# The second unit of the first attention stacked in the second attention's buffers

## The chip, the cores and the metric

The kernel runs on one core of a Trainium2 chip. A core has five engines with queues of their own: TensorE (PE) multiplies matrices into eight PSUM banks, VectorE (DVE), ScalarE (ACT) and GpSimd (POOL) work on what lies in SBUF and PSUM (POOL not on PSUM), and SyncE (SP) issues most of the DMAs; ACT issues a few. The queues run in program order and wait for each other by semaphores. The metric is the device time of one launch in microseconds.

## The reference: one decoder layer

The input is x (64 sequences of 64 tokens, 128 channels) and a context tensor of the same shape. Three blocks follow each other, each with a residual and a layer norm:

```python
x = _layernorm(x + _L0_attn_ref(x, w_qkv, w_out))           # self-attention, 16 heads of 8
x = _layernorm(x + _L0_xattn_ref(x, ctx_1024, ctx_1024, ...))  # query, key, value projections with
                                                            # bias, rotary positions, causal window
x = _layernorm(x + _L0_ffn_ref(x, ...))                     # router, top 2 of 8 experts + a shared one
```

An attention computes q, k, v = x·W, scores = q·k per head (for the second attention with rotated q and k and with a mask), the maximum and sum of exp over the keys, the context = probs·v and its output projection.

## The kernel before, in words

The 4096 tokens are 8 groups of 512. A *unit* is one attention for one group: ("A", n) is the first attention of group n, ("B", n) the second. `UNITS` is A0 A1 A2 B0 A3 B1 A4 B2 A5 B3 A6 B4 A7 B5 B6 B7. Every engine walks through the same *slots*: in slot s, u = unit(s) has its transposed scores (`t_scores`), exponentials (`exps`), context and output projection done; v = unit(s+1) has its scores done, of which DVE takes the negated maxima (`maxima`, `tensor_reduce`), and PE and ACT turn and send them; w = unit(s+2) is projected, split into a high and a low fp16 part, and spilled to scratch in HBM. The unit before u, if it is an A, is turned for the B of the same group, and the experts run on groups whose B is done. The order inside a slot is written out by hand in a function `slot(s)` for each engine; there is no planner.

Scores of several heads in one matmul need operands in *stacks*: `q_rows` and `k_rows` (rows: one DMA, `stack_rows`) and `q_block` and `k_block` (block diagonal, the rest zero: a DMA for each head in a stack, `stack_blocks`). They are read back from scratch with another order of rows. The stacks for the scores are q_rows and k_block, those for the transposed scores q_block and k_rows; q_block also gets a row of maxima. There is one set of these four buffers for A (4 heads in a stack, 96 rows from partition 0) and one for B (2 heads, 48 rows from partition 64, and the masks in partitions 0 to 63). So the stacks of one A unit can be written only when the A unit before it has read them.

What stands once at the start: POOL zeroes the A buffers, then those of B (`clear`, a memset of 32-bit words); DVE copies the masks into the four B buffers (`place_masks`, L1186) between slot -1 and slot 0. In slots 0 and 1 the keys' blocks of A1 and A2 are sent from ACT (`send_key_blocks`, L823), and the maxima of A1 and A2 too (`send_maxima`, L829).

In slot 1 PE projects the values of A2 and of B0 one after the other before the output projection of A1 (`project_v`, L504 to L506; `out_project`, L636); in the other slots there is one values' projection. `logits` of the router stands in the last of a slot's four steps (t = 3). The layer norms are on POOL: `norm_rows` gets 1/std by a power (L407), subtracts the mean (L408) and multiplies (L412). `rope_sum_and_lo` on POOL (L396, L400) adds the two rotated halves of B's keys and queries.

Of the kernel before, what the change touches and what calls it, by code (L numbers as in the profile page):

```python
# [101 lines left out]
def decoder_layer(nc, x, x_t, ctx_t, weights, router, row_consts, v_biases, biases, c_ident, c_masks,  # L104
                  c_den_ones, c_spread, out):
    ctx = ExitStack()
    with ctx:
# [79 lines left out]


# [21 lines left out]
        zeroed, cleared = per_attention("zeroed"), sem("cleared")  # L210
# [39 lines left out]
        def _(sp):  # L250
# [17 lines left out]
            def stack_rows(a, n, part):  # L268
# [4 lines left out]
                sp.dma_start(rows[a][first:first + 3 * DH * n_r], src).then_inc(done[a], 16)  # L273

            def stack_blocks(a, n, part):
# [4 lines left out]
                for r in range(n_r):  # L280
                    sp.dma_start(blocks[a][first + r:first + 3 * DH * n_r:n_r, r], src[r]).then_inc(done[a], 16)
# [11 lines left out]
            def stack_for_t(a, n, part):  # L293

                if n > 0:
                    sp.wait_ge(t_written[a], 8 * n)
# [6 lines left out]
            def free_scratch(a, n):  # L303
                if n > 1:
                    sp.wait_ge(scores_stacked[a], STACK[a] * (n - 1))
                    sp.wait_ge(t_stacked[a], STACK[a] * (n - 1))

            def maxima(a, n):
                sp.wait_ge(max_t_ready[a], n + 1)
                if n > 0:  # L310
                    sp.wait_ge(t_written[a], 8 * n)
                row = q_block[a][MAX_ROW[a]:MAX_ROW[a] + 1].rearrange("p r g t -> p (r g) t")
                sp.dma_start(row, neg_max_t[a][:]).then_inc(max_stacked[a], 16)

            def slot(s):
# [5 lines left out]
                if w:  # L321
# [5 lines left out]
                    else:  # L327
                        spill(a, n, "k")
                        if n == 0:
                            sp.wait_ge(zeroed[a], ZERO_FILLS[a])  # L330
                            sp.wait_ge(cleared, CLEARED)
                        stack_for_scores(a, n, "k")
                        spill(a, n, "q")
                if v and (s == -1 or (u and u[0] == v[0])):
                    stack_for_t(*v, "q")
                    stack_for_t(*v, "k")
                if w and a == "A":
                    if n == 0:
                        sp.wait_ge(zeroed[a], ZERO_FILLS[a])
                    stack_for_scores(a, n, "q")  # L340
                    if n not in BY_SCALAR:
                        stack_for_scores(a, n, "k")
                if v and not (v[0] == "A" and v[1] in BY_SCALAR):
# [3 lines left out]
                if w and s > -2 and not (v and v[0] == a):  # L347
                    stack_for_t(a, n, "q")
# [36 lines left out]
        def _(pool):  # L385
# [17 lines left out]
            def norm_rows(n, j, source, dst):  # L403
# [3 lines left out]
                pool.tensor_tensor(rstd[j][:], veps[:], half_neg[:], ALU.pow).then_inc(rstd_ready[j], 1)  # L407
                pool.tensor_tensor(source, source, mean_var[j][:, :, 0:1].to_broadcast([P, TILES, D]),  # L408
# [897 lines left out]
```

## Time and profile before

| | us |
|---|---|
| median of 3 runs | 441.73 |
| the three runs | 438.55, 441.73, 442.14 |
| the profiled execution | 438.69 |
| span in its trace | 436.7 |

| engine | busy us | share of the span |
|---|---|---|
| PE matmul | 373.0 | 85% |
| PE weight load | 277.7 | 64% |
| DVE | 335.2 | 77% |
| ACT | 222.3 | 51% |
| POOL | 172.7 | 40% |

Busy times are of one execution. The span counts from the first to the last instruction; the device time of the same execution is 2.0 us longer. The page also divides the span into 40 slices of 10.9 us: PE is busy at nine tenths or more from the 14th slice to the 34th, and much less in the first eight. The trace's times are from the start of the span. Slot 0 begins at 26.5 us, slot 1 at 54.7, slot 2 at 76.7, slot 3 at 95.3.

### The profile page before, as it was taken

To read this page: it belongs to the slowest core of one execution; us is meant where nothing else is said; L and a number is where in the kernel's file an instruction comes from. 1 tells how busy PE (TensorE), PEld (TensorE's weight loads), DVE (VectorE), ACT (ScalarE), POOL (GpSimd) and SP (SyncE) were. 2 spreads that over 40 slices of the span, in tenths; PEclk is the share of its full clock that TensorE was granted. 3 is DMA by queue.
4 is the path that set the end of the run, shared out by engine and by line. 5 is a ranking of instruction groups with operands and counts; after the bars stand their busy time and mean duration, and the time that the engine had idled before them with its cause. 6 is when DMAs were issued, how large, how long until landed. Compare 5 with 4: busy or idle time off the path is not lost.

```text
span 436.7 us, 15845 instructions
## 1 busy us (share of the span) xinstructions
PE 373.0 (85%) x6628; PEld 277.7 (64%) x6628; DVE 335.2 (77%) x934; ACT 222.3 (51%) x400; POOL 172.7 (40%) x167
## 2 busy tenths in 40 slices
PE   3445887778779999999999999999989999897891
PEld 1113756556557677768777777777767788675671
DVE  5599473767557869986998789968998699498883
ACT  3313245535345566556765657574645576715430
POOL 8494172608310714272245424453536150221122
PEclk9966998999889999999999999999999999999997
DMA  6682466944774168335833473339231804000001
GB/s 195 190 251 96 118 232 171 194 128 129 136 191 118 39 139 202 92 109 140 168 104 119 127 149 104 114 113 148 85 99 46 176 19 87 4 2 0 26 1 48
DMA packets 26582, 50.33 MB, mean 115 GB/s; under 512 B 3984, under 2 KB 17296, under 8 KB 24976
## 3 DMA queue, kind: packets, MB, share of 16 engines
q1 hardware_dynamic: 26160, 48.51, 43.5%
q8 instruction: 52, 0.85, 0.9%
q10 hardware_dynamic: 352, 0.82, 0.6%
q14 instruction: 18, 0.15, 0.1%
HBM read 34.37 MB, written 14.68 MB: 112 GB/s over the span
## 4 chain that ended last, share of the span: by engine, by line
PE 50%; DVE 30%; POOL 5%; DMA 5%; issue 5%; ACT 2%; SPq 2%; POOLq 0%; DVEq 0%; ACTq 0%
PE bank L668 10%; PE bank L559 10%; DVE moe L1114 6%; PE bank L605 6%; PE bank L615 5%; PE bank L636 4%; PE bank L495 4%; PE bank L497 3%; PE bank L496 3%; DVE neg_maxB L1002 3%; DMA q_rowsB<-scratch_qB 3%; DVE inv_den L1009 2%; DVE stats L1025 2%; PE bank L550 2%; DVE roped L982 1%
## 5 line engine op out<-in xcount | busy, mean ns | idle before, releaser
L841 ACT ACTIVATE probs<-bank 128x512 f32<-128x512 f32 x128 | 69.5, 596 | 56.1 <-PE bank L559 54.9
L1114 DVE SCALAR_TENSOR_TENSOR moe<-bank,gate,moe 128x128 f32<-128x128 f32 x256 | 71.9, 343 | 12.7 <-PE bank L668 11.5
L668 PEld LDWEIGHTS bank<-w,act_h 128*128 128x128 f32 x576 | 72.2, 191 | 11.5 <-ACT act_h L861 5.1
L861 ACT ACTIVATE act_h<-bank 128x512 f32<-128x512 f32 x72 | 41.4, 591 | 72.2 <-PE bank L497 72.0
L668 PE MATMUL bank<-w,act_h 128*128 128x128 f32 x576 | 75.4, 278 | 2.9 <-ACT act_h L861 2.8
L1002 DVE TENSOR_REDUCE neg_maxA<-bank 128x8 f16<-128x512 f32 x64 | 40.3, 684 | 16.3 <-PE bank L559 16.3
L1002 DVE TENSOR_REDUCE neg_maxB<-bank 128x8 f16<-128x512 f32 x64 | 40.9, 689 | 10.6 <-PE bank L559 10.6
L615 PE MATMUL bank<-probs,den_ones 128*32 128x128 f32 x1024 | 41.2, 276 | 0.1
L405 POOL TENSOR_TENSOR veps<-mean_varA,eps 128x4 f32<-128x4 f32 x8 | 2.8, 345 | 84.1 <-DVE mean_varA L1028 84.1
L636 PE MATMUL bank<-wo,ctx_s 128*64 128x128 f32 x512 | 33.1, 284 | 2.4 <-DVE ctx_s L1018 2.4
L495 PE MATMUL bank<-x2t,w 128*128 128x512 f16 x84 | 33.0, 392 | 2.1 <-ACT v_blockA L806 1.4
L559 PE MATMUL bank<-k_blockA,q_rowsA 128*64 128x256 f16 x256 | 23.5, 291 | 12.7 <-DMA k_blockA<-scratch_kA 7.6
L496 PE MATMUL bank<-x2t,w 128*128 128x512 f16 x84 | 32.8, 391 | 0.0
L497 PE MATMUL bank<-x2t,w 128*128 128x512 f16 x84 | 32.8, 391 | 0.0
L854 ACT ACT_TABLE_LOAD x25 | 32.1, 1283 | 0.4
L636 PEld LDWEIGHTS bank<-wo,ctx_s 128*64 128x64 f32 x512 | 29.2, 143 | 4.8 <-DVE ctx_s L1018 3.2
L405 POOL TENSOR_TENSOR veps<-mean_varB,eps 128x4 f32<-128x4 f32 x8 | 1.6, 201 | 76.7 <-DVE mean_varB L1028 76.7
L559 PE MATMUL bank<-k_blockB,q_rowsB 128*64 128x128 f16 x512 | 22.8, 226 | 7.8 <-DMA q_rowsB<-scratch_qB 4.2
L615 PEld LDWEIGHTS bank<-probs,den_ones 128*32 128x32 f32 x1024 | 27.0, 112 | 0.4 <-issue 0.3
L559 PEld LDWEIGHTS bank<-k_blockA,q_rowsA 128*64 128x64 f16 x256 | 11.5, 113 | 21.7 <-DMA k_blockA<-scratch_kA 9.2
L559 PE MATMUL bank<-q_blockA,k_rowsA 128*64 128x256 f16 x256 | 21.7, 292 | 3.6 <-DMA q_blockA<-neg_max_tA 3.3
L559 PEld LDWEIGHTS bank<-k_blockB,q_rowsB 128*64 128x64 f16 x512 | 17.1, 112 | 11.9 <-issue 4.8
(171 smaller groups left out, 812.2 us busy)
## 6 DMA issues: line engine op xcount, KB each, us to landing
q_rowsA<-scratch_qA SPq DMA_DIRECT2D x8, 384.0 KB
q_blockA<-scratch_qA SPq DMA_DIRECT2D x32, 96.0 KB
k_rowsA<-scratch_kA SPq DMA_DIRECT2D x8, 384.0 KB
k_blockB<-scratch_kB SPq DMA_DIRECT2D x16, 192.0 KB
q_rowsB<-scratch_qB SPq DMA_DIRECT2D x8, 384.0 KB
q_blockB<-scratch_qB SPq DMA_DIRECT2D x16, 192.0 KB
k_rowsB<-scratch_kB SPq DMA_DIRECT2D x8, 384.0 KB
k_blockA<-scratch_kA SPq DMA_DIRECT2D x24, 96.0 KB
```

Of the source, the lines that this page charges most:

```text
L495: pe.matmul(dst, weights16[:, 0, slot, :], moving16[:, 0, :], start=True, stop=False)
L496: pe.matmul(dst, weights16[:, 0, slot, :], moving16[:, 1, :], start=False, stop=False)
L497: return pe.matmul(dst, weights16[:, 1, slot, :], moving16[:, 0, :], start=False, stop=True)
L559: mm = pe.matmul(dst[64 * b:64 * b + 64, gg * width:gg * width + width], rows[a][:, g, lo:lo + 64], blocks[a][:, :, g, lo:lo + 64], start= ...
L615: md = pe.matmul(y_bank[32 * c:32 * c + 32, 0:2 * S], den_ones[:, 2 * t + x, :], heads[:, c, x], start=(t == 0 and x == 0), stop=(t == TIL ...
L636: mm = pe.matmul(y_bank[64 * b:64 * b + 64, t * P:(t + 1) * P], ctx_s[:, t, i, :], wo[:, first + 2 * i + b, :], start=(i == 0), stop=(i == ...
L668: mm = pe.matmul(to[:, t * P:(t + 1) * P], source[:, t * P:(t + 1) * P], w2[:, e, :], start=True, stop=True)
L841: act.activation(probs[:, (TILES * s + t) % RING, half * 512:half * 512 + 512], place["t", a, n, t, half][:, :], ACT.Exp, scale=SCALE)\
L854: act.activation(warm[:, at:at + 1], half_neg[:, 0:1], function).then_inc(warm_written, 1)
L861: act.activation(act_h[:, index % 4, :], place["h", n, e][:, :], ACT.Silu, scale=1 / W_SCALE).then_inc(silu_ready, 1)
L1002: dve.tensor_reduce(neg_max[a][:, t, :].rearrange("p (r g) -> p g r", r=n_r)[:, n_g * half:n_g * half + n_g, :], place["scores", a, n, t, ...
L1114: ins = dve.scalar_tensor_tensor(out=moe[:, n % 2, t, :], in0=place["expert", n, e][:, t * P:(t + 1) * P], scalar=gate[:, n % 2, t, column ...
```

## The change

The unit A1 is a *guest*: its four stacks lie in B's buffers, in partitions 0 to 95 and seen with A's shape (`rows_of`, `blocks_of`), and semaphores of stacks count by the buffers' set (`home`) and no longer by the attention. So A0, A1, A2, B0, A3, ... alternate between the two sets from the first unit on. What follows from it in the code:

- POOL zeroes all of k_blockB, the spare rows of q_rowsB and k_rowsB, and q_blockB before slot -1's work; when A1 has been read, it zeroes the upper halves of k_blockB (in slot 0) and of q_blockB (in slot 1) a second time.
- DVE places the masks after A1 has been read: q_rowsB and two halves of k_blockB in slot 1, k_rowsB and two halves of q_blockB in slot 2, one copy after each of the maxima of t = 0, 1, 2.
- A0's q_block goes from ACT's queue in slot -1 and A0's k_rows earlier on SP's. A1's and A2's key blocks go from SP. Maxima of A0 and A1 go from ACT, those of A2 from SP.
- PE does `logits` at t = 2 in place of t = 3, and where two values' projections stand in a slot (slot 1 alone), the second comes after `out_project`.
- The last layer norm (of C, group 7) has its two big steps on DVE, in four `tensor_scalar` of 128x128, in place of two on POOL.

```diff
-ZERO_FILLS = {"A": 5, "B": 4}
-CLEARED = 5
-BY_SCALAR = (1, 2)
+ZERO_FILLS = 5
+GUEST_SCORES, GUEST_T, VALUES_CLEARED, KEYS_AGAIN, QUERIES_AGAIN = 2, 4, 5, 6, 7
+KEYS_BY_SCALAR, QUERIES_BY_SCALAR, MAXIMA_BY_SCALAR = (), (("A", 0),), (("A", 0), ("A", 1))
+GUEST = ("A", 1)
+def home(u):
+    return "B" if u == GUEST else u[0]
+def at_home_before(u):
+    i = UNITS.index(u)
+    return next((b for b in reversed(UNITS[:i]) if home(b) == home(u)), None)
+ROWS_BY_VECTOR = (("C", NG - 1),)
...
+        def rows_of(rows, u):
+            return rows["B"][:, 0:H // HEADS_IN["A"]] if u == GUEST else rows[u[0]][:]
+        def blocks_of(blocks, u):
+            if u == GUEST:
+                return blocks["B"][:].rearrange("p x (y g) t -> p (x y) g t", y=2)
+            return blocks[u[0]][:]
...
             def stack_for_scores(a, n, part):
-                if n > 0:
-                    sp.wait_ge(scores_written[a], 8 * n)
+                there = at_home_before((a, n))
+                if there:
+                    sp.wait_ge(scores_written[there[0]], 8 * there[1] + 8)
+                if (a, n) == GUEST:
+                    sp.wait_ge(cleared, GUEST_SCORES)
+                if (a, n) == ("B", 0):
+                    sp.wait_ge(cleared, KEYS_AGAIN)
...
                 pool.tensor_tensor(rstd[j][:], veps[:], half_neg[:], ALU.pow).then_inc(rstd_ready[j], 1)
+                if (j, n) in ROWS_BY_VECTOR:
+                    return
...
+                if s == 0:
+                    pool.wait_ge(cleared, VALUES_CLEARED)
+                    pool.wait_ge(in_split["B"], 1)
+                    pool.wait_ge(scores_written["A"], 16)
+                    clear(k_block["B"][S:P], cleared)
+                    pool.wait_ge(cleared, KEYS_AGAIN)
+                if s == 1:
+                    pool.wait_ge(cleared, KEYS_AGAIN)
+                    pool.wait_ge(split_ready["B"], 2)
+                    pool.wait_ge(t_written["A"], 16)
+                    clear(q_block["B"][S:P], cleared)
+                    pool.wait_ge(cleared, QUERIES_AGAIN)
...
             slot(-2)
+            clear(k_block["B"][:], cleared)
+            pool.wait_ge(cleared, 1)
+            clear(q_rows["B"][96:128], cleared)
+            pool.wait_ge(cleared, 2)
+            pool.memset(k_rows["B"][96:128], 1.0).then_inc(cleared, 1)
+            pool.wait_ge(cleared, 3)
             clear(q_block["B"][:], cleared)
             slot(-1)
             pool.wait_ge(in_split["A"], 3)
-            clear(k_block["B"][S:P], cleared)
-            pool.wait_ge(cleared, 2)
-            clear(q_rows["B"][96:128], cleared)
-            pool.wait_ge(cleared, 3)
-            pool.memset(k_rows["B"][96:128], 1.0).then_inc(cleared, 1)
...
-                for i in (s + 1, s + 2):
-                    if values_at(i) == s:
-                        project_v(*unit(i))
+                values = [unit(i) for i in (s + 1, s + 2) if values_at(i) == s]
+                for i in values[:1]:
+                    project_v(*i)
                 experts(s, 1)
                 experts(s, 2)
                 if u:
                     out_project(*u)
+                for i in values[1:]:
+                    project_v(*i)
...
+                    if t == 0 and v in QUERIES_BY_SCALAR:
+                        send_query_blocks(*v)
...
-                if v and v[0] == "A" and v[1] in BY_SCALAR:
-                    send_maxima("A", v[1])
-                if w and w[0] == "A" and w[1] in BY_SCALAR:
-                    send_key_blocks("A", w[1])
+                if v in MAXIMA_BY_SCALAR:
+                    send_maxima(*v)
...
+            def masks_in(s, part):
+                if s == 1:
+                    dve.wait_ge(scores_written["A"], 16)
+                    rows, blocks, kind = q_rows["B"], k_block["B"], 1
+                else:
+                    dve.wait_ge(t_written["A"], 16)
+                    rows, blocks, kind = k_rows["B"], q_block["B"], 2
+                if part == 0:
+                    place_masks(rows[0:S].rearrange("p c (b s) -> p (c b) s", s=S), 0)
+                else:
+                    place_masks(blocks[0:S, part - 1].rearrange("p x (b s) -> p (x b) s", s=S), kind)
...
-                    if t == 3 and before and before[0] == "B":
+                    if t == 2 and before and before[0] == "B":
                         router_logits(before[1])
...
+                    if s in (1, 2) and t < 3:
+                        masks_in(s, t)
...
-            place_masks(q_rows["B"][0:S].rearrange("p c (b s) -> p (c b) s", s=S), 0)
-            place_masks(k_block["B"][0:S].rearrange("p c x (b s) -> p (c x b) s", s=S), 1)
-            place_masks(k_rows["B"][0:S].rearrange("p c (b s) -> p (c b) s", s=S), 0)
-            dve.wait_ge(cleared, 1)
-            place_masks(q_block["B"][0:S].rearrange("p c x (b s) -> p (c x b) s", s=S), 2)
```

The order of instructions on DVE around slot 0, before (`w` is the low part of weights, `neg_maxA` the maxima of A0 and then of A1, COPY the masks):

```order
L1002 TENSOR_REDUCE neg_maxA<-bank 128x2x4 x6
L1181 SCALAR_TENSOR_TENSOR w<-roped,w 128x640
L1186 COPY q_rowsB<-masks 64x4096
L1186 COPY k_blockB<-masks 64x8192
L1186 COPY k_rowsB<-masks 64x4096
L1186 COPY q_blockB<-masks 64x8192
L969 SCALAR_TENSOR_TENSOR split_qA<-bank,split_qA 128x512
L1002 TENSOR_REDUCE neg_maxA<-bank 128x2x4 x2
```

The same engine in slot 1 of the changed kernel, from the rotated keys of B0 to the sums of A1:

```order
L1082 SCALAR_TENSOR_TENSOR roped<-bank,bias_s,rows 128x512 x2
L1102 TENSOR_REDUCE neg_maxA<-bank 128x2x4 x2
L1256 COPY q_rowsB<-masks 64x4096
L1102 TENSOR_REDUCE neg_maxA<-bank 128x2x4 x2
L1161 TENSOR_TENSOR x1t<-bank,x1t 128x512
L1256 COPY k_blockB<-masks 64x4096
L1102 TENSOR_REDUCE neg_maxA<-bank 128x2x4 x2
L1082 SCALAR_TENSOR_TENSOR roped<-bank,bias_s,rows 128x512 x2
L1256 COPY k_blockB<-masks 64x4096
L1102 TENSOR_REDUCE neg_maxA<-bank 128x2x4 x2
L1109 RECIPROCAL inv_den<-bank 128x128
L1111 CAST inv_hi<-inv_den 128x128
```

Four copies between slots have become six of 64x4096; slot 2 has the other three in the same way.

POOL in slot 1 of the changed kernel, from the norm of A0 (end of slot 0) to that of A1:

```order
L461 TENSOR_TENSOR resA<-resA,rstdA 128x512
L443 TENSOR_TENSOR rope_sum<-roped 128x512
L447 TENSOR_TENSOR split_kB<-rope_sum,split_kB 128x512
L437 TENSOR_TENSOR xt<-xt 128x512
L470 TENSOR_TENSOR x1b<-resA,v_bias 128x512
L443 TENSOR_TENSOR rope_sum<-roped 128x512
L447 TENSOR_TENSOR split_qB<-rope_sum,split_qB 128x512
L475 MEMSET q_blockB 64x4096
L452 TENSOR_TENSOR veps<-mean_varA,eps 128x4
```

The memset is new there, and all else stands as before; another one, of k_blockB, is new in slot 0 ahead of the norm of A0.

## Rows read from the trace of the kernel before

**Rows 1.** Stretches: length, busy of PE, PEld, DVE, ACT, POOL, granted clock, DMA share, GB/s.
```profile
26.50:41.00 14.50, 6.23 (x34) 2.37 (x34) 14.50 (x7) 3.34 (x6) 10.71 (x3) 0.59 0.54 168
```

**Rows 2.** Timeline of PE, slot 0: start, duration, instruction, [idle before, releaser].
```profile
34.60 1.06 PE L559 MATMUL bank<-k_blockA,q_rowsA 128*64 128x256 f16 x8 [2.31 <-DMA k_blockA<-scratch_kA]
...
40.71 0.41 PE L559 MATMUL bank<-k_blockA,q_rowsA 128*64 128x256 f16 x4 [2.67 <-DVE neg_maxA L1002]
...
46.48 0.71 PE L559 MATMUL bank<-k_blockA,q_rowsA 128*64 128x256 f16 x8
```

**Rows 3.** Timeline of DVE, slot 0: a copy of masks, and inv_hi of A0.
```profile
30.97 4.61 DVE L1186 COPY k_rowsB<-masks 64x4096 f16<-64x4096 f16 x1
...
50.15 0.23 DVE L1011 CAST inv_hi<-inv_den 128x128 f16<-128x128 f32 x1
```

**Rows 4.** Timeline of POOL, from the start to slot 0.
```profile
5.92 3.52 POOL L450 MEMSET q_blockA<- 128x4096 uint32 x1
...
10.36 1.15 POOL L390 TENSOR_TENSOR x2t<-xt,x2t 128x512 f16<-128x512 f32 x1 [0.64 <-ACT x2t L781]
11.45 3.51 POOL L450 MEMSET q_blockB<- 128x4096 uint32 x1
...
28.96 5.54 POOL L468 MEMSET k_rowsB<- 32x4096 f16 x1
```

**Rows 5.** Timeline of DVE, start of the kernel.
```profile
5.58 0.69 DVE L1199 TENSOR_TENSOR xt<-xt 128x512 f16<-128x512 f32 x1
...
10.41 4.63 DVE L1202 CAST ident<-ident 128x128 f16<-128x128 f32 x1
```

**Rows 6.** Timeline of ACT, and the landing times of L829's DMAs.
```profile
25.77 0.57 ACT L815 CAST neg_max_tA<-bank 16x512 f16<-16x512 f32 x1 [4.49 <-PE bank L581]
25.83 3.54 ACTq L823 DMA_DIRECT2D k_blockA<-scratch_kA  x4
...
DMA to landing us min/median/max: 2.2/3.3/4.5
```

**Rows 7.** Timeline of SP: A0's last spill and key blocks, A1's last spill.
```profile
10.52 0.32 SPq L266 DMA_DIRECT2D scratch_kA<-split_kA  x1
...
12.38 3.08 SPq L281 DMA_DIRECT2D k_blockA<-scratch_kA  x4
...
21.53 0.32 SPq L266 DMA_DIRECT2D scratch_kA<-split_kA  x1
```

**Rows 8.** Stretches, as in Rows 1: slot 1's and slot 2's four steps.
```profile
56.10:68.00 11.90, 10.31 (x271) 7.54 (x270) 8.64 (x17) 6.48 (x13) 9.32 (x9) 1.00 0.64 210
...
80.30:90.40 10.10, 9.57 (x291) 7.43 (x291) 6.86 (x13) 5.33 (x10) 5.47 (x5) 1.00 0.86 205
```

**Rows 9.** Timeline of POOL, slot 1.
```profile
59.80 1.27 POOL L396 TENSOR_TENSOR rope_sum<-roped 128x512 f32<-128x512 f32 x1
...
64.40 1.27 POOL L421 TENSOR_TENSOR x1b<-resA,v_bias 128x512 f32<-128x512 f32 x1
...
68.16 1.15 POOL L400 TENSOR_TENSOR split_qB<-rope_sum,split_qB 128x512 f16<-128x512 f32 x1 [0.79 <-ACT split_qB L794]
```

**Rows 10.** Timelines of PE (three rows), ACT and DVE, from slot 1 to slot 2.
```profile
72.45 0.22 PE L504 MATMUL bank<-w,ct 128*128 128x128 f16 x1 [1.39 <-ACT v_blockA L806]
...
73.68 3.10 PE L636 MATMUL bank<-wo,ctx_s 128*64 128x128 f32 x32
...
80.33 0.64 PE L559 MATMUL bank<-k_blockB,q_rowsB 128*64 128x128 f16 x16 [2.21 <-DMA q_rowsB<-scratch_qB]
...
75.02 1.27 ACT L945 ACTIVATE w<-act_h 128x1280 f16<-128x1280 f32 x1
...
78.77 1.46 DVE L1181 SCALAR_TENSOR_TENSOR w<-act_h,w 128x1280 f16<-128x1280 f32 x1
```

**Rows 11.** Timeline of PE, slot 4, and of POOL, the end.
```profile
127.15 0.69 PE L559 MATMUL bank<-k_blockB,q_rowsB 128*64 128x128 f16 x10 [3.01 <-issue]
...
431.96 1.04 POOL L408 TENSOR_TENSOR moe<-moe,mean_varC 128x512 f32<-128x512 f32 x1
```

More of the change, by code:

```diff
@@ L49, with stacked_by, maxima_by @@
 STACK = {"A": 16 + 16 * 4, "B": 16 + 16 * 2}
-ZERO_FILLS = {"A": 5, "B": 4}
-CLEARED = 5
-BY_SCALAR = (1, 2)
+ZERO_FILLS = 5
[7 more added lines that the diff above has]
+    return next((b for b in reversed(UNITS[:i]) if home(b) == home(u)), None)
+def stacked_by(u):
+    return sum(STACK[b[0]] for b in UNITS[:UNITS.index(u) + 1] if home(b) == home(u))
+def maxima_by(u):
+    return 16 * sum(home(b) == home(u) for b in UNITS[:UNITS.index(u) + 1])
 def turn_at(u):
@@ L272, in stack_rows @@
                 src = scratch[part + a][n % 2].rearrange("s (e g) t -> (s e) g t", g=H // n_r)
-                sp.dma_start(rows[a][first:first + 3 * DH * n_r], src).then_inc(done[a], 16)
+                sp.dma_start(rows_of(rows, (a, n))[first:first + 3 * DH * n_r], src)\
+                  .then_inc(done[home((a, n))], 16)
             def stack_blocks(a, n, part):
@@ L346, in slot @@
                     stack_for_scores(a, n, "q")
-                if w and s > -2 and not (v and v[0] == a):
-                    stack_for_t(a, n, "q")
+                if w and not (v and home(v) == home(w)):
+                    if w not in QUERIES_BY_SCALAR:
+                        stack_for_t(a, n, "q")
                     stack_for_t(a, n, "k")
@@ L410, in norm_rows @@
                 pool.wait_ge(rstd_ready[j], n + 1)
-                pool.wait_ge(centred[j], n + 1)
+                pool.wait_ge(centred[j], n + 1 - sum((j, m) in ROWS_BY_VECTOR for m in range(n)))
                 pool.tensor_tensor(dst, source, rstd[j][:].unsqueeze(2).to_broadcast([P, TILES, D]),
@@ L422, in add_out_bias, with clear @@
                                    ALU.add).then_inc(biased, 1)
+            def clear(buf, done):
+                pool.memset(buf.bitcast(U32), 0).then_inc(done, 1)
             def slot(s):
@@ L446, in slot @@
                     norm_rows(n, "B", res["B"][:], x2[:, n % 2])
-            def clear(buf, done):
-                pool.memset(buf.bitcast(U32), 0).then_inc(done, 1)
             clear(k_block["A"][:], zeroed["A"])
@@ L551, in turn, with half_scores @@
                 mm.then_inc(x_turned[a], 1)
-            def half_scores(dst, t, half, a, rows, blocks):
+            def half_scores(dst, t, half, a, n, rows, blocks):
+                rows, blocks = rows_of(rows, (a, n)), blocks_of(blocks, (a, n))
                 n_g, width = H // HEADS_IN[a] // 2, HEADS_IN[a] * S
@@ L727, in slot @@
                             context(*u, 1)
-                    if t == 3 and before and before[0] == "B":
+                        if t == 2 and before and before[0] == "B":
+                            logits(before[1])
+                    if not u and t == 2 and before and before[0] == "B":
                         logits(before[1])
@@ L918, in slot @@
                         input_hi(*after)
+                    if t == 3 and w in KEYS_BY_SCALAR:
+                        send_key_blocks(*w)
                 if w and w[0] == "B":
@@ L1019, in normalise, with norm_rows @@
                                   ALU.mult).then_inc(ctx_s_ready[a], 1)
+            def norm_rows(n, j, source):
+                dst = x2[:, n % 2] if j == "B" else source
+                dve.wait_ge(rstd_ready[j], n + 1)
+                for t in range(TILES):
+                    ins = dve.tensor_scalar(dst[:, t, :], source[:, t, :], mean_var[j][:, t, 0:1],
+                                            rstd[j][:, t:t + 1], ALU.subtract, ALU.mult)
+                ins.then_inc(normed[j], 1)
             def statistics(n, j, source):
@@ L1151, in slot @@
                 for t in range(TILES):
-                    if t == 3 and before and before[0] == "B":
+                    if t == 2 and before and before[0] == "B":
                         router_logits(before[1])
@@ L1183, in weight_lo @@
                    .then_inc(w_split, 1)
-            def place_masks(rows, kind):
-                dve.tensor_copy(rows, masks[:, kind:kind + 1, :].to_broadcast([S, rows.shape[1], S]))\
-                   .then_inc(zeroed["B"], 1)
             def sum_out_bias():
```

112 lines of the change are left out of this document (76 added, 36 removed).

## The prediction

> **What bounds the kernel now.** I read the page's 40 slices first: PE is at nine tenths or more in the middle and at three to eight in the first eight slices. In the middle a change of DVE's or POOL's work is worth nothing unless PE waits for it; the head, up to slot 2, is where a wait counts. Next, the stretch 26.5 to 41.0 [rows 1]: DVE is busy for all 14.50 us, PE for 6.23, at a granted clock of 0.59. The timeline of PE says what it waits for there [rows 2]: at 34.60 for A1's key blocks, which came from ACT's queue, and at 40.71 for DVE, which had not freed a bank. DVE's timeline says why: it was copying masks, one of them for 4.61 us [rows 3]. A microsecond here moves all that follows, since each later stage starts when this one has handed on.
>
> **How long a copy takes.** POOL's memset of k_rowsB ends at 28.96 + 5.54 = 34.50 [rows 4]; the copy into k_rowsB was due at 30.97 and ends at 35.58 [rows 3], so it took 1.1 us and waited 3.5. The memset itself took 5.54 where one of the same length takes 3.51 [rows 4]: it too had waited, for the copy before. So the two engines shut each other out in such copies, for whole instructions. The cast of ident shows more: ready at 10.41, it ended at 15.04 [rows 5], when POOL's memset ended, though between them POOL had changed from x2t's low part (10.36 to 11.51) to that memset (11.45) [rows 4]. **When POOL's instructions follow each other without a gap, DVE waits for all of them.** I take this from that one case.
>
> The Trainium skill (SBUF — State Buffer, Who interferes with whom) says that whoever issues first gets the shared port pair for the whole instruction and the other fully blocks; it doesn't say that a follower on POOL keeps it. By one instruction's wait alone the first copy of slot 1, below, would wait 0.8 us in place of 2.0 and the sum would be 1 to 2 us lower; I go by the row.
>
> A subtraction with both inputs in SBUF was not held up: it took 0.69 us at 5.58 [rows 5], beside the start of a memset at 5.92 [rows 4]. So of the sums' three steps only inv_hi, a cast, is held by a memset, not inv_lo.
>
> **The parts, one by one.**
>
> 1. *Slot 0 without the masks and with A1's own buffers.* The row of maxima goes out from ACT when L815 has ended, at 26.34, and lands 3.3 us later (2.2 to 4.5) [rows 6]: transposed scores of A0 at 29.7. A1's key blocks: for A0 their first issue came 1.86 after the spill's last (10.52 to 12.38), and four take 3.08; A1's spill is issued at 21.53 [rows 7]. So 23.4 + 3.1 + 3.3 = 29.8; with the 5.2 us that A1's took from their last issue (25.83 + 3.54 = 29.37, to 34.60) [rows 2, 6] 31.7. PE needs them at 30.8 (29.7 + 1.06). Then a projection of keys (near 1.3), the next transposed scores (1.06) and A1's second scores at 34.0, not 40.71 [rows 2]. From there the work is the same. **-6.7** (-3.2 if the keys land as late as 34.60; -7.5 at best). Hidden here: POOL's four clears end at 15.0 + 1.8 + 3.5 + 3.5, with gaps 24.1, before SP comes to A1's q_block (26.5); q_rowsB is clear by 17. ACT's four issues of A0's q_block take 3.54 [rows 6], 20.8 to 24.3, and push the cast of A2's input (0.6); with POOL's low part (1.15) [rows 4] it is done near 26.1, and PE's projection waits for L815's end anyhow. If that cover of 0.3 goes, the excess is paid in full.
>
> 2. *The second clear of k_blockB* starts when A1's scores are written. They end at 47.19 [rows 2] and inv_hi of A0 comes at 50.15 [rows 3], 3.0 later; the memset takes 3.5 and holds it: **+0.6** (0 to +1). Norm A0 on POOL is 5 us later and doesn't feel it.
>
> 3. *Six copies in slots 1 and 2*, 6 × 1.07 = 6.4 us of DVE. DVE idles there in the steps by 11.90 - 8.64 = 3.3 and 10.10 - 6.86 = 3.2 us [rows 8], together 6.5. So their own length fits and their cost is what they wait for POOL. In slot 1, in the trace's times (all shifted alike): the first is due at 59.0, in L412, behind which L396 follows at once and ends at 61.07 [rows 9]: 2.0. The second is due near 63.9, in the low part of xt, behind which L421 follows at once to 65.67 [rows 9]: 1.8. The third starts ahead of rope_sum. In slot 2 one of three falls on such a pair: 1.4. **+5.1** (0.5 to 15). Queued behind a copy are maxima and rotated queries: PE waits for a bank, SP for q_rowsB.
>
> 4. *The second clear of q_blockB* stands behind L400 (68.16 to 69.31) [rows 9]. inv_hi is due before L400 ends and gets in at the gap: 0. Were it due 0.5 us later, it would wait for 3.5. The stacks of B0's q_block, issued at 73.8 before, wait for it till 72.9: nothing. Norm A1 starts later still.
>
> 5. *out_project ahead of B0's values* and SP's order. PE waited 1.39 us for the bank of B0's values, ahead of the projection that then took 3.10 [rows 10]; now the projection fills that wait, and the two end 1.4 earlier, near 75.4. q_rowsB, for which PE waited 2.21 at 80.33 [rows 10], no longer stands behind five DMAs of A2 on SP's queue and doesn't end last. What is late next is DVE's w (L1181), and behind it the maxima of B0. It needs the high part, which ACT made at 75.02 to 76.29 [rows 10] behind B0's v_block. That block now comes at 75.4, so the high part ends near 78.0, and w starts then in place of 78.77 [rows 10]: 0.8 earlier, and 1.9 if PE ran at its higher clock, 2.4 GHz, where the 3.10 shrinks by 1.1 as PE's other steps of slot 1 do. **-1.0** (0 to -2.1).
>
> 6. *logits at t = 2*: PE has the same work in another order, DVE's small steps fall where it waits for PE. **-0.3** (-1 to +0.5), over six slots.
>
> 7. *The last norm.* L408 and L412, 1.04 each with issue 2.2 [rows 11], give way to four DVE instructions on 128x128; a DVE instruction on the same 512 columns took 0.69 [rows 5], with issue 0.9. **-1.3** (-1 to -1.5).
>
> Sum: -6.7 + 0.6 + 5.1 - 1.0 - 0.3 - 1.3 = **-3.6**. On the profiled execution's 438.69 that is 435.1. The median of the runs is 3.04 higher; from it the sum gives 438.1. I can't say which one the new runs resemble, since a stop of PE of 3.01 us put down to issue [rows 11] can come or not; I take the middle, **436.6**.
>
> **The rivals.**
>
> *A. Covered.* The copies meet gaps (0.5 us of waits in all) and w starts 2.1 earlier: 4.6 and 1.1 less. -9.3: 429.4 and 432.4, middle **430.9**. For it: POOL idles for 2.6 of 11.9 us in slot 1's steps and for 4.6 of 10.1 in slot 2's [rows 8]. Against it: in slot 1 it is busy at 78%.
>
> *B. Slower: DVE and POOL in each other's way.* Each of the six copies is due inside a pair of POOL's instructions and waits 1.9 (as two of three above), 11.4 in all, and so inv_hi of A1 comes after L400 and waits for q_blockB's clear, 3.5. 14.9 in place of 5.1: +6.2, 444.9 and 447.9, middle **446.4**. It decides from waits of 8.7 us on, where the gain is gone. For it: waits of 3.5 us and more at 10.41 and 30.97 [rows 3, 5]. Against: the six would all have to hit.
>
> *C. A1's keys land as late as before.* The same kinds of transfers are on the way at 21 to 30 us, 384 KB of A0's q_block among them. Slot 0 gives 3.2 (second scores 3 us after 34.60): -0.1, 438.6 and 441.6, middle **440.1**. For it: the 5.2 us of landing above. Against it: wo, xn and xt, which went out beside A1's blocks, now come behind them.
>
> **Chances.** The sum 0.48, A 0.22, B 0.15, C 0.15. The sum's own range is 432 to 441. To hold 8 in 10, the range goes down just past the middle of A and up half way to B: **430.0 to 443.5**. About 1% (4.4 us) is what a measurement of this kernel tells from no change: below 437.3 lie A, half of the sum's case and little of C: 0.50. Above 446.1: half of B, 0.08. The rest, 0.42.
>
> **What would show it.** Of 1: DVE's maxima of A1 begin near 31 and run without copies, PE's second scores at 34, slot 1 six us earlier. Wrong: PE waits there for k_blockB or for x2t's low part. Of 2 and 4: the length of inv_hi in slots 0 and 1, 0.23 alone. Of 3: the lengths of the six COPY rows; 1.1 each is rival A, 3 each rival B. Of 5: no values' projection ahead of L636's successor, and w's start against ACT's high part. Of 7: 2.6 to 2.8 us from the last mean_var to the issue of out, not 3.6. The forecast is wrong as a whole if PE stops for issue at new places in the head, or if the lead at slot 3 doesn't reach the end, where PE is the bound.

## The result: 1.5% faster, and where the profile after differs

The changed kernel took 434.65 us (median of 6, 433.68 to 435.99) against 441.94 of the kernel before beside it (438.55 to 442.87): a ratio of 0.985, 95% interval 0.982 to 0.988. A second set of 6 runs (e10 below) gave 435.52 and 0.988 (0.984 to 0.993). The profiled execution took 434.46, its span 432.4. The one of before was at the low end of its runs (438.69, span 436.7), so that the two traces differ by 4.3 us and the medians by 7.3. No run that lies over 1.5% above the fastest of its kernel is in a ratio, though it is in the medians (one of e12's, two of the first 19 of the kernel before).

I follow the lead by one mark in each slot, the start of DVE's reciprocal of the softmax's sums (`inv_den`), read from DVE's timeline. "The sums of A0" below means that start. DVE then splits it into a high and a low fp16 part (`inv_hi`, `inv_lo`), for which PE waits:

| start of inv_den, us | A0 | A1 | A2 | B0 | A3 | slot 14 | span |
|---|---|---|---|---|---|---|---|
| before | 49.16 | 68.01 | 90.34 | 107.92 | 132.76 | 361.07 | 436.7 |
| after | 39.59 | 64.42 | 86.69 | 104.36 | 128.63 | 357.55 | 432.4 |
| lead | 9.6 | 3.6 | 3.7 | 3.6 | 4.1 | 3.5 | 4.3 |

By the sums of A0 9.6 us are gained, by those of A1 6.0 of them are given back, and from then on the lead stays. The stretches of [rows 1, 8], cut anew (same columns):

```profile
26.50:41.00 14.50, 11.92 (x266) 7.82 (x264) 7.74 (x12) 7.10 (x13) 5.31 (x3) 1.00 0.67 215
41.00:56.00 15.00, 11.83 (x130) 8.63 (x134) 9.17 (x22) 4.84 (x9) 6.09 (x7) 0.77 0.69 218
56.00:77.50 21.50, 15.95 (x320) 11.35 (x314) 14.51 (x26) 10.55 (x20) 15.73 (x10) 0.92 0.55 124
77.50:96.70 19.20, 15.30 (x389) 11.80 (x389) 16.21 (x30) 7.77 (x14) 5.99 (x6) 1.00 0.54 160
```

In the first PE is busy for 11.92 of 14.50 us where it was 6.23, and DVE's 14.50 are 7.74. In the second the clock is 0.77. PE's timeline answers [rows 2]:

```profile
28.79 1.06 PE L622 MATMUL bank<-q_blockA,k_rowsA 128*64 128x256 f16 x8 [1.04 <-DMA q_blockA<-neg_max_tA]
29.61 1.09 PE L622 MATMUL bank<-k_blockB,q_rowsB 128*64 128x256 f16 x8
...
32.49 0.60 PE L622 MATMUL bank<-k_blockB,q_rowsB 128*64 128x256 f16 x8
...
41.74 0.23 PE L695 MATMUL bank<-inv_hi,spread 128*128 128x128 f16 x1 [2.02 <-DVE inv_lo L1113]
...
43.58 2.95 PE L707 MATMUL bank<-wo,ctx_s 128*64 128x128 f32 x32
...
53.36 1.12 PE L612 MATMUL bank<-ident,resA 128*128 128x128 f32 x4 [2.21 <-POOL resA L461]
54.41 1.06 PE L622 MATMUL bank<-q_blockB,k_rowsB 128*64 128x256 f16 x8
55.40 0.87 PE L676 MATMUL bank<-probs,v_blockA 128*32 128x64 f32 x24
```

A1's keys are there without a wait, its second scores come at 32.49 instead of 40.71 [rows 2], and at twice the rate (0.60 where the first took 1.09). Then PE stands still twice: 2.02 us for the sums, and 2.21 for the turn of A0's normalised rows. Behind the first, 32 matmuls of L707 take 2.95 (1.97 in slot 1); behind the second, those of L622 take 1.06 again. DVE and POOL show both causes:

```profile
40.58 0.78 DVE L1111 CAST inv_hi<-inv_den 128x128 f16<-128x128 f32 x1
...
46.58 0.69 DVE L1153 TENSOR_TENSOR resA<-bank,xn 128x512 f32<-128x512 f32 x1 [3.41 <-PE bank L707]
...
51.20 1.21 DVE L1256 COPY q_rowsB<-masks 64x4096 f16<-64x4096 f16 x1
...
55.74 1.21 DVE L1256 COPY k_blockB<-masks 64x4096 f16<-64x4096 f16 x1
...
62.09 1.21 DVE L1256 COPY k_blockB<-masks 64x4096 f16<-64x4096 f16 x1
...
65.39 1.06 DVE L1111 CAST inv_hi<-inv_den 128x128 f16<-128x128 f32 x1
...
73.73 1.49 DVE L1310 SCALAR_TENSOR_TENSOR w<-act_h,w 128x1280 f16<-128x1280 f32 x1 [1.39 <-ACT rw L1058]
...
80.79 1.85 DVE L1256 COPY q_blockB<-masks 64x4096 f16<-64x4096 f16 x1
```

```profile
37.77 3.51 POOL L475 MEMSET k_blockB<- 64x4096 uint32 x1 [1.21 <-PE bank L622]
...
51.19 2.12 POOL L461 TENSOR_TENSOR resA<-resA,rstdA 128x512 f32<-128x512 f32 x1
...
55.76 2.21 POOL L447 TENSOR_TENSOR split_kB<-rope_sum,split_kB 128x512 f16<-128x512 f32 x1 [1.22 <-ACT split_kB L869]
...
62.25 2.18 POOL L443 TENSOR_TENSOR rope_sum<-roped 128x512 f32<-128x512 f32 x1 [1.95 <-DVE roped L1082]
65.22 1.15 POOL L447 TENSOR_TENSOR split_qB<-rope_sum,split_qB 128x512 f16<-128x512 f32 x1 [0.79 <-ACT split_qB L869]
66.48 3.51 POOL L475 MEMSET q_blockB<- 64x4096 uint32 x1
...
80.40 1.16 POOL L437 TENSOR_TENSOR ct<-ct 128x512 f16<-128x512 f32 x1 [3.10 <-ACT ct L856]
81.52 2.25 POOL L470 TENSOR_TENSOR x1b<-resA,v_bias 128x512 f32<-128x512 f32 x1
```

The copies meet POOL, as forecast, but it is mostly POOL that waits. At 51.19 both are ready within 0.01 us; the copy runs for 1.21, and L461 (1.04 in the kernel before) takes 2.12. Three more of POOL's instructions are about 1 us longer in the same way. So the copies of slot 1 cost DVE only their own length and POOL 3.0 us of waiting, the first of it on the path: norm, turn, PE. At the end two POOL passes are gone [rows 11]:

```profile
427.75 1.01 POOL L454 TENSOR_TENSOR rstdC<-veps,half_neg 128x4 f32<-128x4 f32 x1
428.79 1.11 DVE L1125 TENSOR_SCALAR moe<-moe,mean_varC,rstdC 128x128 f32<-128x128 f32 x4 [1.40 <-POOL rstdC L454]
```

### The profile page after: what moved, and what is told of

Read it like the earlier page. It is cut to its first block, busy times and chain, and to the rows that moved or that the text cites. A ratio compares the mean times of both kernels' runs of the same rounds, so it can differ in the third digit from the quotient of the medians.

```text
span 432.4 us, 15862 instructions
## 1 busy us (share of the span) xinstructions
PE 374.7 (87%) x6628; PEld 278.8 (64%) x6628; DVE 329.9 (76%) x940; ACT 222.6 (51%) x400; POOL 177.6 (41%) x167
## 4 chain that ended last, share of the span: by engine, by line
PE 52%; DVE 33%; issue 6%; POOL 3%; ACT 3%; DMA 2%; SPq 1%; POOLq 0%; DVEq 0%; ACTq 0%
PE bank L622 10%; PE bank L739 9%; DVE moe L1224 7%; PE bank L676 7%; PE bank L686 6%; PE bank L707 5%; PE bank L557 4%; DVE inv_den L1109 3%; PE bank L559 3%; PE bank L558 3%; DVE neg_maxB L1102 3%; DVE stats L1133 2%; PE bank L612 2%; DVE roped L1082 2%; DVE neg_maxA L1102 1%
## 5 line engine op out<-in xcount | busy, mean ns | idle before, releaser
L707 PE MATMUL bank<-wo,ctx_s 128*64 128x128 f32 x512 | 33.2, 285 | 1.9 <-DVE ctx_s L1118 1.9
L707 PEld LDWEIGHTS bank<-wo,ctx_s 128*64 128x64 f32 x512 | 29.3, 143 | 4.3 <-DVE ctx_s L1118 2.7
L452 POOL TENSOR_TENSOR veps<-mean_varA,eps 128x4 f32<-128x4 f32 x8 | 1.6, 200 | 71.5 <-DVE mean_varA L1136 71.5
L622 PE MATMUL bank<-k_blockB,q_rowsB 128*64 128x128 f16 (+1 forms) x544 | 25.7, 229 | 5.9 <-DVE neg_maxB L1102 3.8
L622 PE MATMUL bank<-k_blockA,q_rowsA 128*64 128x256 f16 x224 | 21.5, 299 | 5.9 <-DMA k_blockA<-scratch_kA 4.0
L622 PE MATMUL bank<-q_blockB,k_rowsB 128*64 128x128 f16 (+1 forms) x544 | 25.4, 227 | 0.9 <-ACT probs L939 0.5
L443 POOL TENSOR_TENSOR rope_sum<-roped 128x512 f32<-128x512 f32 x16 | 21.3, 1330 | 11.3 <-DVE roped L1082 11.2
L622 PEld LDWEIGHTS bank<-k_blockB,q_rowsB 128*64 128x64 f16 x544 | 19.5, 112 | 9.5 <-DVE neg_maxB L1102 5.9
```

The costliest lines, as they stand in the source:

```text
L622: mm = pe.matmul(dst[64 * b:64 * b + 64, gg * width:gg * width + width], rows[:, g, lo:lo + 64], blocks[:, :, g, lo:lo + 64], start=True, ...
L707: mm = pe.matmul(y_bank[64 * b:64 * b + 64, t * P:(t + 1) * P], ctx_s[:, t, i, :], wo[:, first + 2 * i + b, :], start=(i == 0), stop=(i == ...
```

## The experiments

The kernel before ran beside each group of experiments: medians 441.45 (19 runs; with e0 to e4), 440.50 (17; e5, e6, e7, e9) and 440.51 (11; e8, e10, e11, e12). Ratios are to these.

**e0_before_again**: no edit.

> The kernel before, unchanged, once more. The one profiled execution of it was the shortest of six runs (438.69 of 438.55 to 442.87), so its trace differs from the changed kernel's by 4.3 us of span where the medians differ by 7.3. Theory one: the usual execution of the kernel before has a stop or a lower clock that the first trace lacks, about 3 us at one place, and this trace, if it is near 442, shows where. Rival: the excess is spread thinly over the slots (0.1 to 0.3 us in each), and no single place shows it. If the execution is again near 438.6 it tells neither.

440.56, ratio 0.999 (0.996 to 1.003). Its sums came at 50.52, 69.36 and 93.81, against 49.16, 68.01 and 90.34 in the first trace: a place in the head alone moves by 2 us from one execution to the next. Most of it has one place, as theory one has it: ahead of the sums of A2 PE waits 1.38 us for k_rowsA (not at all in the first trace) and 2.92 for q_rowsB (2.21), and runs at its lower rate behind that. So a difference of 2 us between two traces in the head proves nothing by itself; this holds for all that follows.

**e1_masks_moved**: the kernel before with only the six copies moved into slots 1 and 2 (and the waits that guard them).

```
+ if s in (1, 2) and t < 3: masks_in(s, t)      # DVE; buffers, clears, orders as before
- place_masks(...)  x4 ahead of slot 0
```

> The kernel before with one part of the change alone: the six copies of masks stand in slots 1 and 2 as in the changed kernel, but A1 keeps A's buffers, and its key blocks still go from ACT after A0's scores. Theory one (DVE's masks and the shared buffers both held slot 0): A1's first scores stay at 34.6, its second scores come at 37 to 38 in place of 40.7, slots 1 and 2 pay for the copies as in the changed kernel, and the time lies at 438.5 to 442, 4 us or more above the changed kernel. Rival (only DVE's masks held it): the time is within 1.5 us of the changed kernel plus the 1 us of its last norm, 434.5 to 437.

441.53, ratio 1.002 (0.998 to 1.007). This is theory one: A1's first scores still wait for its keys (34.93), and the second come at 38.17. The sums of A0 come 4.2 us earlier than in the first trace (44.96), and by A2 nothing of that is left (90.65 against 90.34; 93.81 in e0). The masks' move alone is worth nothing; the rest of the change has to come with it. Which part of that rest brings the keys, the second set of buffers or the other queue that sends them, was not tried apart; A1's key blocks could not be sent before A0's scores had read the one set. How a copy and POOL meet is seen here best, the copy's row on DVE first, POOL's two behind it:

```profile
62.08 2.01 DVE L1148 COPY k_blockB<-masks 64x4096 f16<-64x4096 f16 x1
```

```profile
61.73 1.28 POOL L420 TENSOR_TENSOR x1b<-resA,v_bias 128x512 f32<-128x512 f32 x1
62.98 2.24 POOL L395 TENSOR_TENSOR rope_sum<-roped 128x512 f32<-128x512 f32 x1
```

The copy waits for the one instruction that runs (0.9), then it gets in, though the next is ready at once, and that one waits for the copy (2.24 for 1.27).

**e3_copies_late** and **e4_copies_early**: the changed kernel with the copies at other places.

```
e3:  - if s in (1, 2) and t < 3: masks_in(s, t)    + if s in (1, 2) and t > 0: masks_in(s, t - 1)
e4:  + slot 0, ahead of add_residual: masks_in(1, 0), masks_in(1, 1), masks_in(1, 2);  slot 2 as it was
```

> The changed kernel with the copies of slots 1 and 2 one step later, after the maxima of t = 1, 2, 3 in place of t = 0, 1, 2. Theory one: in slot 1 the first copy (51.20) started together with POOL's multiplication of norm A0 (51.19), which then took 2.12 us in place of 1.04; the turn of A0 came late, PE stood, and its clock fell to the lower level for 54 to 59 us. With the copy 1.2 us later the norm is done first: L461 takes 1.04, norm A0 ends near 52.2, PE's context of A1 runs at 2.4 GHz, and the time is 1 to 3 us less, 431.5 to 433.5. Rival (a copy costs its own length wherever it stands in these steps): no change, 434 to 435.5.

> The changed kernel with slot 1's three copies at the end of slot 0, where DVE waits 3.41 us for A0's output projection (43.2 to 46.6) and POOL has just ended its clear (41.3). Theory one: the copies (3 x 1.1) fit into that wait, slot 1 is free of them, norm A0 is on time: 3 to 4 us less, 430.5 to 432. Rival: PE's faster clock, which this may bring to slot 0, shortens the wait, and residual A0 comes up to 1.5 us later than it could: 1 to 2 us less, 432.5 to 433.5. A third: the lead is taken back in slot 2, by B0's q_rows or the high part of the experts' weights: no change.

e3: 434.59, ratio 0.984 (0.982 to 0.987). e4: 432.88, ratio 0.980 (0.977 to 0.984). So e3 missed its theory (431.5 to 433.5) and met the rival, no change; e4 missed its own too (430.5 to 432) and met its first rival. In both the norm's L461 is 1.04 again, the turn waits 1.14 us and not 2.21, and PE keeps its rate behind it. In e3 the sums of A1 come at 62.08, 2.3 earlier than in the changed kernel, but those of A2 only 0.7 earlier: now a copy stands just ahead of them (84.88), and PE ran at its lower rate from 76.7 to 80.3. In e4 they come 3.1 and 1.9 earlier (a stop of PE for issue of 1.88 us at 78.22 lies between the two), and the copies lie where DVE had waited 3.41 us:

```profile
44.12 1.21 DVE L1256 COPY q_rowsB<-masks 64x4096 f16<-64x4096 f16 x1
45.26 2.35 DVE L1256 COPY k_blockB<-masks 64x4096 f16<-64x4096 f16 x2
47.53 0.68 DVE L1153 TENSOR_TENSOR resA<-bank,xn 128x512 f32<-128x512 f32 x1
```

They are a little too long for it. The residual (resA) starts 6.90 us after the sums of A0, as in the changed kernel's first trace (6.99), where out_project ran at PE's lower rate; with the higher rate and no copies there (e10) it is 5.65, with two of them (e12) 5.76.

**e5_logits_t3**, **e6_values_first**, **e7_clear_later**, **e9_last_norm_pool**: one edit of the change undone or moved in each.

```
e5:  PE logits and DVE router_logits at t == 3, as before
e6:  for i in values: project_v(*i)        # both ahead of out_project, as before
e7:  + pool.wait_ge(inv_ready["A"], 2)     # ahead of clear(k_block["B"]...) in slot 0
e9:  ROWS_BY_VECTOR = ()
```

> The changed kernel, with the router's logits back at t=3 on TensorE and VectorE in every slot (from slot 4 on, twelve slots in four-slot groups have them). Theory one (the prediction's step 6): the place of the logits is worth 0.3 us; the time is 434.6 to 435.2 beside 434.7 of the change. Rival: the later logits push the gates behind the sums in each of the four expert slots, 0.5 us or more each, which gives 436.5 to 437.5 and means that step 6 carries a good part of the 7 us. Third: no effect at all or a gain (below 434.5), and the whole lead is the buffers' and the last norm's.

436.0 (8 runs), ratio 0.989 (0.985 to 0.992): between theory one and the rival, and it can't be told from the changed kernel's. Its trace can be read better. From the sums of slot 5 to those of slot 14 the kernel before took 206.28 and 206.37 us (first trace, e0), the changed one 206.66 to 206.85 in five traces without a stop for issue in between (e7, e9, e10, e11, e12), e5 207.02 with one of 0.88. So the earlier logits **cost** 0.4 us there. The intervals that begin at the sums of A4, A5 and A6 are about 0.13 shorter, those that end at the sums of slots 12 and 14 are 0.5 and 0.3 longer. In these two PE waits for DVE, which now has the router's small steps ahead of the maxima that free a bank. Neither wait is there in the kernel before or in e5 (here the changed kernel; 0.50 at the first place in e10):

```profile
307.55 0.38 PE L557 MATMUL bank<-x1t,w 128*128 128x512 f16 x1 [0.49 <-DVE neg_maxB L1102]
...
355.16 0.41 PE L622 MATMUL bank<-k_blockB,q_rowsB 128*64 128x128 f16 x8 [0.29 <-DVE neg_maxB L1102]
```

> The changed kernel, with both projections of values again ahead of out_project in slot 1. Theory one (step 5): out_project of A1 starts behind B0's values, 0.7 us later (12 matmuls at 0.06 us by 70.21 to 71.06 in the changed kernel's trace); the low part of w at L1310 waits for ScalarE's rw anyway, so nothing of it reaches the end: 434.6 to 435.4 beside 434.7. Rival: the residual's statistics and the norm that POOL makes of them are on the path (A1's normalised rows are turned at 83.64 for B0's second attention), all 0.7 us and a little clock come back: 435.5 to 436.5.

436.04 (10 runs), ratio 0.992 (0.988 to 0.996): in the rival's range, though the interval touches that of the changed kernel's second set. From the sums of A1 to those of A2 it took 25.46 us, the changed kernel 22.27, since out_project now comes behind both values' projections and at the lower rate:

```profile
70.11 3.68 PE L707 MATMUL bank<-wo,ctx_s 128*64 128x128 f32 x32
```

> The changed kernel, with POOL's second clear of k_blockB waiting for inv_lo of slot 0 as well, so that it runs at 42.2 to 45.7 (POOL is idle there until 48.7), not at 37.77 to 41.3 where it holds VectorE's cast of inv_hi. Theory one (step 2): inv_hi takes 0.39 instead of 0.78, PE starts again 0.4 us earlier, at 41.3; its clock still falls, since it is idle for 1.6 us anyway; resA comes 0.4 to 0.6 us earlier and the later waits swallow half of it: 434.2 to 434.6 beside 434.7. Rival (the clock): the shorter stop lets PE keep its higher clock, out_project takes 1.97 instead of 2.95, resA is ready at 44.9 instead of 46.58, the turn, and with it the context of slot 1, come 1.5 us earlier: 432.5 to 433.5.

433.72 (4 runs), ratio 0.983 (0.977 to 0.989): below theory one, just above the rival, and not to be told from the changed kernel. inv_hi takes 0.23, PE waits 1.47 instead of 2.02 and L708 (the former L707) takes 1.97: resA is ready 5.09 us after the sums' start where it was 6.99.

```profile
41.29 0.23 DVE L1112 CAST inv_hi<-inv_den 128x128 f16<-128x128 f32 x1
...
45.39 0.69 DVE L1154 TENSOR_TENSOR resA<-bank,xn 128x512 f32<-128x512 f32 x1 [2.07 <-PE bank L708]
```

The rival on the clock looked right here, but the changed kernel's repeat (e10) took 1.97 there too, behind a cast of 0.78, and had resA 5.65 after the sums' start. So the clear costs 0.55 us. Whether PE's rate falls there differs between executions of one kernel: with the clear at its place out_project of A0 took 2.95 to 3.45 us in four traces (the changed kernel, e3, e5, e6) and 1.97 in five (e4, e8, e9, e10, e12). With the later clear it took 1.97 in both (e7, e11), which is too few to say that the shorter stop does it.

> The changed kernel, with the last norm of the rows on POOL again (two passes over 128x512), VectorE's four instructions gone. Theory one (step 7, sized by the two traces): from POOL's veps to the norm's end 2.43 us in the changed kernel and 3.48 in the one before, so 1.0 to 1.3 us come back: 435.7 to 436.0 beside 434.7. Rival: the output's transfer hides part of it or the two engines' exchange costs the same: within 0.3 us of 434.7.

436.43 (4 runs), ratio 0.989 (0.984 to 0.994). From the start of POOL's veps to the end of the last pass it takes 3.48 us, 2.43 in the changed kernel: 1.05, as theory one has it; the median is 0.4 above its range.

**e10_after_again**, **e8_best**, **e11_late_and_clear**, **e12_two_early**, on one chip.

```
e8:   e4, and masks_in(2, 0) behind add_residual in slot 1
e11:  e7's wait; slot 1's copies at t = 1, 2, 3; slot 2's as in e8
e12:  e8, but of slot 1's copies two in slot 0, the third at t == 3 of slot 1
```

> The changed kernel once more, on the chip of the next three. Theory one: its ratio to the kernel before is within 0.004 of the first 0.985, and its profiled execution has the same stops in slots 0 and 1 (VectorE's q_rowsB copy and POOL's norm of A0 side by side, the turn of x1t after 52). What differs from its first trace are TensorE's stops for issue near 122, and places where the granted clock falls after a wait of 1.6 to 2.5 us: I expect one or two such falls at 1.1 to 1.7 us each. Rival: the whole lead over the kernel before is such luck, and the ratio comes to 0.99 or more.

> Slot 1's three copies stand in slot 0, between the normalised context and the residual, as in e4_copies_early, and the first of slot 2's (k_rowsB) stands behind the residual's statistics in slot 1, where VectorE waited 1.39 us for ScalarE's rw. Theory one (what the copies cost is the engine that waits beside them): 0 to 1.2 us less than e4's 432.9, so 431.7 to 432.9, 2 to 3 us less than the changed kernel on the same chip, since slot 2 has one copy less between the maxima of B0. Rival: the copy at the end of slot 1 holds POOL's veps and the norm of A1, and the low part of w starts later; it is no better than e4: 433 to 433.5.

> Three edits to the changed kernel together: POOL's clear of k_blockB behind inv_lo of slot 0 (as in e7_clear_later), slot 1's copies after t=1, 2, 3 (as in e3_copies_late), and k_rowsB's copy at the end of slot 1. Theory one: the two local gains add, since they stand in a row (residual of A0 1.2 us earlier, then the turn 1.1 us earlier); the sums of A1 come at 61 (64.4 in the changed kernel) and the time is 432 to 433 if 2 of these 3.4 us stay. Rival: as in e3_copies_late, where 2.3 us were gained at the sums of A1 and lost before those of A2, slot 1's end waits for other work (the low part of w, the copy ahead of the sums): 434 to 435, as the changed kernel.

> As e8_best, but only two of slot 1's copies stand in slot 0 and the third stands in slot 1 after t=3, ahead of the sums. Theory one: in slot 0 VectorE has 2.07 us free and three copies took 3.6 (the residual was 0.95 us late in e4_copies_early); with two, the residual is 0.2 us late or less, but the third copy stands ahead of the sums of A1 and takes 1.2 us there: the same as e8_best within 0.5. Rival: TensorE has other work at the sums and the copy is free: 0.5 to 1 us better than e8_best.

| | median (runs) | ratio, interval | inv_den A0, A1, A2 | slot 14 |
|---|---|---|---|---|
| e10, changed | 435.52 (6) | 0.988 (0.984-0.993) | 41.26, 64.83, 87.11 | 357.35 |
| e8 | 434.38 (6) | 0.985 (0.980-0.990) | 40.64, 61.34, 82.66 | 354.43 |
| e11 | 433.13 (6) | 0.985 (0.979-0.991) | 39.54, 60.22, 81.00 | 351.88 |
| e12 | 433.90 (6; 432.86 without the slowest) | 0.984 (0.979-0.990) | 41.38, 61.30, 83.57 | 352.93 |

e10 came as expected: the same stops in slots 0 and 1 (L461 2.11), and two falls of the granted clock, told below. In the others the local theories held, the times less so: e8 is 1.5 above its expectation and above its rival too, e11 0.1 above; e12 is within 0.5 of e8, as expected. k_rowsB's copy fits in DVE's wait for ScalarE (w waits 0.29 instead of 1.39), POOL's veps beside it waits for the copy, off the path. The traces lead e10's by 2.9 to 5.5 us in slot 14. The medians lead by 1.1 to 2.7 only, and the intervals overlap: that one of the three beats the changed kernel is likely but not shown. None of them is ahead of e4, whose ratio, 0.980, is the lowest of all (4 runs, on another chip).

```profile
68.52 1.19 DVE L1256 COPY k_rowsB<-masks 64x4096 f16<-64x4096 f16 x1
70.00 1.49 DVE L1315 SCALAR_TENSOR_TENSOR w<-act_h,w 128x1280 f16<-128x1280 f32 x1 [0.29 <-ACT rw L1058]
```

```profile
68.75 1.02 POOL L452 TENSOR_TENSOR veps<-mean_varA,eps 128x4 f32<-128x4 f32 x1 [2.49 <-DVE mean_varA L1136]
```

## Why the prediction was right, step by step

436.6 was forecast; the 12 runs of the changed kernel have a median of 435.1. On the profiled execution the sum said 435.1, and it took 434.46 (in e10 437.48).

Part of this is luck. The sum is a lead of 3.6 us; the medians lead by 7.3 and 5.0. The forecast's base, half way between the profiled execution and the median, took back some of what the sum lacked. And on the two first traces two terms miss in opposite ways: up to the sums of A0 the lead is 9.6 and not 6.7, and from there to those of A2 5.9 are lost and not 4.7 (0.6 + 5.1 - 1.0).

1. *Slot 0, -6.7.* The keys landed in time (no wait at 29.61; 0.84 in e10), the second scores came 8.2 us earlier in the first trace and 6.9 in e10 (33.76). It was more than forecast: in all eleven traces of the changed kernel and its variants (the first, and e3 to e12) the sums of A0 come between 39.50 and 41.38, 7.8 to 9.7 earlier than 49.16. The term has no part for PE's rate, which is reached earlier: the context of A0 ran at 1.08 for 32 matmuls before (42.20) and at 0.65 now (34.10), and in the first trace the second scores too (0.60 at 32.49; still 1.06 in e10 at 33.76).
2. *Second clear of k_blockB, +0.6.* Right: inv_hi 0.78 for 0.23, and e7 gave it back.
3. *The copies, +5.1.* The size was about right, the engine wrong. From the sums of A0 to those of A2 the kernel before took 41.18 us (43.29 in e0), the changed one 47.10 and 45.85 (e10), e8 42.02 and e11 41.46: better places take away 3.8 to 5.6 in the traces, though the medians of e8 and e11 are only 1.1 and 2.4 lower. But DVE waited hardly at all. Five of the six copies took 1.21, which is what a copy takes with POOL idle (e4, 44.12), and the sixth 1.85: 0.64 us of waiting, where the sum had 5.1. Four of POOL's instructions waited 4.0. **The failed piece is the sentence that DVE waits for all of POOL's instructions when they follow without a gap.** The copy at 62.08 in e1 waited for one, and so did that at 80.79 above, where L470 follows L437 at once. This agrees with the Trainium skill (SBUF — State Buffer, Who interferes with whom): issue order decides, and the loser waits until the one instruction ends. I had weighed that rule and set it aside for one case, the cast of ident. Twelve of the fourteen traces have it again. In the other two, e7 and e11, the cast starts 0.01 and 0.02 us ahead of POOL's instruction and takes 0.22, and the next instruction waits in its place (the changed kernel's rows, then e7's):

```profile
10.29 4.62 DVE L1327 CAST ident<-ident 128x128 f16<-128x128 f32 x1
11.38 3.54 DVE L1329 TENSOR_SCALAR bias_s<-bias 128x4 f32<-128x4 f32 x1
```

```profile
10.09 0.22 DVE L1328 CAST ident<-ident 128x128 f16<-128x128 f32 x1
10.22 4.57 DVE L1330 TENSOR_SCALAR bias_s<-bias 128x4 f32<-128x4 f32 x1
```

The prediction overlooked the row behind the cast: the next instruction of DVE is recorded from 11.38, when POOL's first one ends (10.23 + 1.15), and both end with the memset that follows (11.32 + 3.51), so this isn't a plain wait for two. And here the follower on POOL is a memset, where it was a tensor_tensor each time that a copy got in between. Whether that decides stays open: no experiment was made on it.
4. *Second clear of q_blockB, 0.* inv_hi of A1 came at 65.39, while L447 ran, and waited for that one (1.06 in all, 0.39 in the kernel before, so 0.7 is lost), not for the memset that follows at 66.48: that part is as forecast.
5. *out_project first, -1.0.* Not shown, and its path was wrong. w comes 9.31 us after the sums of A1 begin (9.32 in e10), not 10.76. But in the first trace of the kernel before out_project ran at PE's lower rate (3.10); in e0, where it took 1.97 in the same old order, w came 9.15 after the sums. So at one rate the order gains w nothing: PE's wait for v_block (1.39) only moved behind B0's values, and w now waits 1.39 for ACT. What the order may do is keep the rate: out_project of A1 took 3.10, 1.97, 3.68 and 3.68 in the four traces with the old order (the kernel before, e0, e1, e6), and 1.97 in eight of the ten with the new one (2.25 in e3, 3.46 in e5). PE's wait for q_rowsB (2.21) is gone, as forecast. In e6 the median is 0.9 us higher than that of the 12 runs, and the trace 3.2 between the sums of A1 and A2, 1.7 of them by the rate.
6. *logits, -0.3.* Wrong sign, small: +0.4 up to slot 14. The term said that DVE's small steps fall where it waits for PE; in slots 12 and 14 they stand ahead of maxima for which PE waits (0.49 and 0.29).
7. *Last norm, -1.3.* Measured -1.05: DVE's four instructions took 1.11, not 0.9.

Rival A (430.9) is what e11 and e12 came near in their profiled executions (431.63 and 431.40), by moved copies; B's waits did occur at four of the six copies, but at 1 us each, not 1.9, and on POOL; C's late keys cost 0.84 in e10, 0.89 in e5 and 0.87 in e12. In the first trace the lead is made of -9.6 at the sums of A0, +5.9 from there to A2, -0.5 to A3 (a stop for issue of 2.57 in place of 3.01 lies there), +0.6 to slot 14 and -0.8 behind it: -4.3 with rounding.

## What to carry to other kernels

When DVE's copies and POOL's tensor_tensors meet, count the wait on both sides: in these traces whichever came second waited until the other's one instruction had ended, about 1 us, and the wait that matters is on the engine whose result another waits for. Put a copy that has no deadline where its own engine waits for another and POOL is idle, and see that it is no longer than that wait at PE's higher rate. When one execution differs from the next by more than the effect, compare intervals between marks that hold no stop, not the ends.

## What was not expected of the hardware

The same wait leaves PE at its rate in one execution and not in the next. Both traces have the stop of 2.49 us for act_h near 400; the stretches (columns as above; the changed kernel, then e10, where the first 1.37 us still belong to the stop):

```profile
402.00:408.50 6.50, 6.48 (x46) 5.28 (x47) 5.86 (x22) 2.25 (x4) 0.46 (x1) 1.00 0.11 43
```

```profile
402.00:408.50 6.50, 5.13 (x24) 3.77 (x25) 5.51 (x19) 2.48 (x6) 1.66 (x2) 0.74 0.10 40
```

```profile
403.37 1.16 PE L739 MATMUL bank<-w,act_h 128*128 128x128 f32 x8 [2.49 <-ACT act_h L959]
...
405.33 1.91 PE L739 MATMUL bank<-w,act_h 128*128 128x128 f32 x8
```

Eight matmuls take 1.91 us instead of 1.05, and the way from the last sums to the end is 1.66 us longer (57.13 for 55.47). Of the fourteen traces seven have this one (e1, e5, e8 to e12) and seven don't (both first ones, e0, e3, e4, e6, e7). It is not the chip alone: on two chips some have it and some don't, on the third all four do (e8, e10, e11, e12). Slot 15 has a second of 1.4 to 1.5 us (e10, e11: 20.9 and 20.8 us for 19.4). With stops of PE for issue of 0.85 to 2.63 us near 120 they could make most of the up to 7 us by which runs of one kernel differ here; only one execution of each kernel has a trace (two of the kernel before and of the changed one), so that this is argued and not shown. The page's clock can mislead on where: in the first stretch above it says 1.00, while L622 took 1.06 till 30.7 and 0.60 from 32.49.
